# Attention in a fused block: the output copy moved behind a unit's fourth exponential, and the value products of its first two steps placed anew

**Trace summary.** One profiled execution on the slowest core, in us unless ns is written; L12 is line 12 of the kernel. 1 busy time (PEld: TensorE's weight loads), 2 busy tenths in 40 slices (PEclk: granted clock), 3 DMA queues, 4 the chain that ended last, 5 costly groups with the idle time before them and its releaser, 6 DMA issues.

```text
span 825.5 us, 17415 instructions
## 1 busy us (share of the span) xinstructions
PE 814.7 (99%) x7024; PEld 345.9 (42%) x7024; DVE 720.9 (87%) x888; ACT 630.5 (76%) x1156; POOL 104.1 (13%) x198
## 2 busy tenths in 40 slices
PE   7999999999999999999999999999999999999998
PEld 5665553333333333333333333333333333344666
DVE  4667789999999999999999999999999999955453
ACT  2342338998988898989988998999899888987231
POOL 4765420000000110000001100000011000003100
PEclk9999999999999999999999999999999999999999
DMA  5226231212212220202031302021312110001111
GB/s 155 71 68 215 93 136 56 52 43 52 46 37 56 69 72 25 66 16 67 15 81 44 82 15 67 19 63 32 79 50 73 43 40 15 16 28 44 41 39 39
DMA packets 29037, 47.95 MB, mean 58 GB/s; under 512 B 9613, under 2 KB 15757, under 8 KB 26909
## 3 DMA queue, kind: packets, MB, share of 16 engines
q1 hardware_dynamic: 28956, 46.84, 20.3%
HBM read 24.77 MB, written 21.76 MB: 56 GB/s over the span
## 4 chain that ended last, share of the span: by engine, by line
PE 92%; ACT 5%; DVE 1%; POOL 1%; DMA 1%; issue 0%; SPq 0%; DVEq 0%; POOLq 0%
PE ps_a L955 35%; PE ps_o L984 34%; PE ps_o L852 5%; PE ps_a L839 3%; PE ps_a L843 2%; PE ps_b L839 2%; ACT probs L586 2%; PE ps_b L843 2%; ACT o_sb L573 2%; PE ps_b L971 2%; PE ps_a L872 1%; PE ps_m L835 1%; PE ps_m L971 1%; PE ps_a L1051 1%; PE ps_o L877 1%; DMA wi<-wd_t 1%
## 5 line engine op out<-in xcount | busy, mean ns | idle before, releaser
L672 DVE TENSOR_REDUCE nmax<-ps_a 128x1 f32<-128x1024 f32 x512 | 612.1, 1220 | 17.0 <-PE ps_a L955 15.5
L586 ACT ACTIVATE probs<-ps_b 128x512 f32<-128x512 f32 x672 | 382.2, 598 | 41.2 <-PE ps_b L971 7.6
L955 PE MATMUL ps_a<-k_stack,q_stack 33*128 33x512 f32 x1024 | 364.7, 441 | 0.2 <-DVE hid L648 0.2
L984 PE MATMUL ps_o<-probs,v_all 128*9 128x256 f32 x4096 | 309.4, 381 | 0.6 <-ACT probs L586 0.6
L971 PE MATMUL ps_b<-q_stack,k_stack 35*128 35x512 f32 x672 | 270.4, 444 | 1.5
L955 PEld LDWEIGHTS ps_a<-k_stack,q_stack 33*128 33x128 f32 x1024 | 152.5, 184 | 211.4 <-DVE nmax L672 183.4
L586 ACT ACTIVATE probs<-ps_m 128x512 f32<-128x512 f32 x336 | 200.9, 598 | 19.5 <-PE ps_m L971 2.0
L971 PE MATMUL ps_m<-q_stack,k_stack 35*128 35x512 f32 x336 | 149.4, 445 | 0.8
L984 PEld LDWEIGHTS ps_o<-probs,v_all 128*9 128x9 f32 x4096 | 64.9, 88 | 179.0 <-ACT probs L586 90.6
L971 PEld LDWEIGHTS ps_b<-q_stack,k_stack 35*128 35x128 f32 x672 | 111.5, 184 | 11.1 <-ACT probs L586 10.2
L506 POOL CAST m_halves<-nmax 128x16 fp32r<-128x16 f32 x32 | 6.3, 198 | 528.1 <-DVE nmax L672 528.0
(11 more groups left out here) (76 smaller groups left out, 411.2 us busy)
## 6 DMA issues: line engine op xcount, KB each, us to landing
q_stack<-q_halves_scratch SPq DMA_DIRECT2D x64, 128.0 KB
k_stack<-k_halves_scratch SPq DMA_DIRECT2D x64, 128.0 KB
outputs_scratch<-o_sb SPq DMA_DIRECT2D x32, 256.0 KB, 2.1
k_halves_scratch<-parts SPq DMA_DIRECT2D x9, 512.0 KB, 3.8
q_halves_scratch<-parts SPq DMA_DIRECT2D x14, 256.0 KB, 2.5
gathered<-outputs_scratch SPq DMA_DIRECT2D x8, 256.0 KB, 3.6
gathered<-inverse_sums_scratch SPq DMA_DIRECT2D x8, 256.0 KB, 3.3
out<-x SPq DMA_DIRECT2D x7, 256.0 KB, 2.3
```

The costliest lines, as they stand in the source:

```text
L586: act.activation(probs[:, s % 2, h, :], score_banks[scores[u, s, k][0]], ACT.Exp, scale=SCALE_QK).then_inc(exp_done, 1)
L672: dve.tensor_reduce(nmax[:, half, j, a, t:t + 1], (bank or ps_a[j])[:, :, :], AX.XY, ALU.max, negate=True).then_inc(max_done, 1)
L955: mm = pe.matmul((bank or ps_a[j])[:, kh, :], q_stack[rows, c, half, a, q0:q0 + P], k_stack[rows, c, a, kh * 512:(kh + 1) * 512], start=Tr ...
L984: mm = pe.matmul(ps_o[VW * h:VW * h + DH + 1, cols], v_all[:, g // BG * KT + s, g % BG * GH + h, :], probs[:, s % 2, h, cols], start=(s == ...
```

**Starting point.**

| what | value |
|---|---|
| time, median of 3 runs | 827.3 us (826.81 to 827.37) |
| the profiled execution, its time and its span | 827.3 us, 825.5 us |
| TensorE matmuls, busy | 814.7 us (99%) |
| VectorE, busy | 720.9 us (87%) |
| ScalarE, busy | 630.5 us (76%) |
| row maxima (L672), 512 of them | 1220 ns each, 17.0 us idle before them |
| output copies (L573), 31 in the attention | 588 ns each, the first at 164.2 us, the last at 755.5 us |
| granted TensorE clock | 0.9 or more of full speed in every slice |

**Computes.**

```python
x = x + 0.5 * ffn(layernorm(x), w_gate, w_up, w_down)
x = x + attn(layernorm(x), qkv_w, qkv_b, out_w, out_b)
x = x + 0.5 * ffn(layernorm(x), w_gate, w_up, w_down)
# attn, per batch and head:
scores = einsum('bnhd,bmhd->bhnm', q, k) / sqrt(8)
out = einsum('bhnm,bmhd->bnhd', softmax(scores), v)
```

**Modification.** In every unit but the first and the last, `copy_o` of the unit before moves from behind the second exponential of the first step to behind the fourth. (In the last unit it stood there before.) The whole group of value products in the first step becomes two halves, one behind the second score pair and one behind the fourth. In the second step the first half goes behind the third score pair instead of the second. The inversion of the sums on VectorE, once in a batch and half, moves one step later.

```diff
-INVERT_STEP = 4
+INVERT_STEP = 5
...
-                        if u > 0 and (s, k) == ((0, 3) if u == LAST else (0, 1)):
+                        if u > 0 and (s, k) == (0, 3):
                             copy_o(u - 1)
...
-            def pv_behind(u, g, c, s, part):
-
-                if s > 0:
-                    pv(u, g, c, s - 1, part)
-                elif u == 0:
+            def pv_behind(u, s, part):
+
+                before = STEPS * u + s - 1
+                if before < 0:
                     fill(BLK // 2)
-                elif part == 0:
-                    pv_whole(u, s)
+                else:
+                    pv(before // STEPS, before % STEPS, part)
+
+            def first_half_behind(u, s):
+
+
+                return 2 if u > 0 and s == 1 else 1
...
                             rows_max(j, kh)
                             scores_b(u, c, half, s, k)
-                            if k == 1 and (z is None or z == 0):
-                                pv_behind(u, g, c, s, 0)
+                            if k == first_half_behind(u, s) and (z is None or z == 0):
+                                pv_behind(u, s, 0)
                         if z is None or z == 0:
-                            pv_behind(u, g, c, s, 1)
+                            pv_behind(u, s, 1)
                         else:
                             pv_whole(u, s)
```

More of the change, by code:

```diff
@@ L973, in scores_b, with pv @@
                           start=True, stop=True).then_inc(s_ready, 1)
-            def pv(u, g, c, s, part):
+            def pv(u, s, part):
                 if part == 0:
@@ L981, in pv @@
                         pe.wait_ge(o_copied, u)
+                g = u // 2
                 cols = slice(part * UQ // 2, (part + 1) * UQ // 2)
@@ L992, in pv_whole @@
                 for part in range(2):
-                    pv(before // STEPS, before // STEPS // 2, None, before % STEPS, part)
-            def pv_behind(u, g, c, s, part):
-                if s > 0:
-                    pv(u, g, c, s - 1, part)
-                elif u == 0:
+                    pv(before // STEPS, before % STEPS, part)
+            def pv_behind(u, s, part):
+                before = STEPS * u + s - 1
+                if before < 0:
                     fill(BLK // 2)
-                elif part == 0:
-                    pv_whole(u, s)
+                else:
+                    pv(before // STEPS, before % STEPS, part)
+            def first_half_behind(u, s):
+                return 2 if u > 0 and s == 1 else 1
             def last_qk(n):
@@ L1093, in _ @@
             for part in range(2):
-                pv(2 * GROUPS - 1, GROUPS - 1, 1, STEPS - 1, part)
+                pv(2 * GROUPS - 1, STEPS - 1, part)
             def second_hidden(n, c):
```

**Forecast.** TensorE was taken to set the pace, with 0.33 us lost at each of 30 boundaries. A net gain of 0.13 us at each makes 4 us: 827.3 - 4 = 823.3 us, range 819.0 to 827.6.

**Outcome.** Change in run time: +0.19%.

The changed kernel takes 828.62 us, median of 16 runs (828.33 to 829.12), against 827.06 us for 16 runs of the kernel before (826.76 to 827.40). The ratio is 1.0019, 95% interval 1.0013 to 1.0026: slower by 1.6 us. The profiled execution has a span of 826.8 us, where before it was 825.5.

What follows compares the result with a forecast made beforehand.

Steps and rivals of the forecast that it cites:

- What bounds the kernel, and what can be won: Attention stage: TensorE sets the pace, 1.21 us a half step; each of 30 unit boundaries loses 0.33 us, at most 9.9 us.
- The first step: First step at a unit's start: runs at 2.42 us; the copy starts 2.73 us behind its start and ends at 3.32.
- The wait for VectorE: Second step: third score pair, wanted near 3.05 us, waits for VectorE's reduction of its tile until 3.20 and starts at 3.22.
- the sum from the stalled pair to the next step: Second step: half group at 3.56 to 3.66 us instead of 3.4, next step 0.14 to 0.27 late; net gain 0.13 a boundary.
- The way to the other side: Third pair waits, drains alone, late tile stalls VectorE: 0.43 us lost a boundary instead of 0.33, 830.3 us; slower, chance 0.11.
- The copy: Output copy at a unit's start: starts 2.73 us behind the first step's start, ends at 3.32, before the half group's unstalled 3.4.

**Why the change made the kernel slower, and where the prediction failed.**

**The main cause.** The change takes away one stall of a unit's second step and puts another in its place. Before, a score pair waited there for an exponential that stood behind the output copy. That wait is gone. But now the third score pair stands one place earlier than it used to, ahead of the half group of value products, and overwrites a tile that VectorE is still reducing. It starts 0.25 us late, and the second step takes 2.80 us instead of the 2.42 of an undisturbed step. Before, it took 2.95, so 0.15 us are won. The first step, which with a whole group of value products took 2.22 us, takes 2.42 with two halves, so 0.20 us are lost. That makes 0.05 us more at each of 30 boundaries: 30 x 0.05 = 1.5 us, and 1.56 were measured. With the reduction of that one tile halved the kernel took 821.7 us instead of 828.6; with the same reduction halved two steps later it took 828.4.

**What bounds the kernel, and what can be won.** The prediction said that TensorE sets the pace with 1.21 us for a half step, that the old boundary loses 0.33 us, and that no more than 30 x 0.33 = 9.9 us can be won. For the order with half groups this held: with both the reduction and the copy halved, 29 of the 30 boundaries were free of their waits, the one read ran at 2.42 us a step, and the kernel took 818.07 us, 9.1 us less than before the change. But the 0.33 us are a net figure: the old second step lost 0.53 us, and the old first step, with its whole group, won 0.20. The change gives up those 0.20 us at every boundary. The prediction's sum holds them, in the first step at 2.42 us, but does not say so.

**The first step.** It was forecast at 2.42 us, and took 2.42. The copy was forecast 2.73 us behind the step's start, and came at 2.72 (421.91 - 419.19). The stall before the second step's second pair is gone, as forecast.

**The wait for VectorE.** The third pair was forecast 3.22 us behind the first step's start, held by the reduction of its tile. It came at 3.25 (422.44 - 419.19), 0.05 us behind the reduction's end. The mechanism was right, and its time within 0.03 us.

**The step that failed: the sum from the stalled pair to the next step.** The prediction put the half group 3.56 to 3.66 us behind the first step's start, against an unstalled place of 3.4, and the next step 0.14 to 0.27 us late, 0.20 in the middle. The half group came at 3.69 and the next step 0.38 us late. Three terms were too small. The pair was let go at 3.25 instead of 3.22: 0.03 us. A pair that starts after a wait and is followed by the half group takes 0.44 us (422.44 to 422.88); it was counted with 0.34 to 0.44, so it lies 0.05 above the middle. And the unstalled place of the half group is 3.32, not 3.4: 0.08 us. The reason is that the fourth pair, with a half group on either side, takes 0.43 us (423.43 to 423.86), where the prediction used the 0.33 of a pair that has a neighbour; in the run with both the reduction and the copy halved the half group starts at 417.74, 3.32 us behind 414.42. Together these are 0.16 of the 0.18 us that were missing. Measured from 3.32 the half group's delay is 0.37 us, and the step keeps all of it. So the 0.13 us that were to be won at a boundary became 0.05 lost, and 823.3 us became 828.6.

**The way to the other side.** The prediction named it: the third pair waits for VectorE and drains alone, the late tile stalls VectorE too, 0.43 us lost, 830.3 us. The first half of this mechanism is what happened, at 0.38 us. The late tile stalls VectorE too:

```profile
423.96 1.23 DVE L672 TENSOR_REDUCE nmax<-ps_a 128x1 f32<-128x1024 f32 x1 [0.37 <-PE ps_a L955]
```

But that stall delays nothing behind it: the third step, from 424.41 to 426.83, takes 2.42 us. The prediction gave a time within 0.2% of the kernel before, where the measured one lies (0.19% above), a chance of 0.16.

**The copy.** The prediction had it done before the half group wants to start, and it was: with half the copy left out the changed kernel took the same 828.62 us. But the copy was the next gate, close behind. It ends 3.31 us behind the first step's start, and a half group that waits for it starts 0.14 us later, at 3.45, where the unstalled place is 3.32; the prediction counted nothing for that. With the reduction alone halved this wait showed, and the second step took 2.57 us. With the half group back behind the second pair, so that no pair waited for VectorE, the kernel took 828.73 us, for the half group then came 0.37 us late, held by the copy; with the shorter copy as well it took 822.8. Either place costs the same, for two different reasons, so neither brings the gain.

Not tried: the moved copy with the whole group kept in the first step, so how much of the 0.20 us could be kept stays open; the moved inversion by itself, though the six steps behind a unit's second take 14.56 us in the mean before and 14.57 after, which leaves it about 0.1 us in all; a third buffer for the tiles that VectorE reduces, and another order of the `scores_a` and `scores_b` tiles in the second step, which would leave all the work in.

**What to carry to other kernels.**

An item that is moved earlier in an engine's order takes all of its own waits with it: look up, for each buffer that it writes, when the reader lets go of it, and count the delay through to the next point that is back on the pace. An engine that keeps up with the pace can still hold a buffer for a whole period of it: VectorE, 88% busy, reduces a tile for 1.23 us where a half step takes 1.21, so a writer that comes early finds the buffer taken. Where two waits end about 0.1 us apart, one can hide the other: halving the copy alone was worth 0.0 us here, halving the reduction alone 6.9, and halving the copy behind the reduction 3.6 more, so test them together and apart. And before a boundary's loss is called a stall, look at each of its steps: the 0.33 us here were a stall of 0.53 less 0.20 that the old order won, and a new order may give up what the old one won.

**What the runs showed of the hardware.**

- A score pair costs 0.24 us between two pairs (417.18 to 417.42 in the run with both the reduction and the copy halved), 0.33 us next to one half group (421.06 behind 420.74 in the changed kernel: 0.32) and 0.43 us between two of them (423.43 to 423.86). So each change between the two kinds of product costs about 0.1 us here. The pairs split the array by rows (33 and 35 rows each) and the half groups by columns (9 of them for each head). The Trainium skill, TensorEngine Tiling (Array Packing), under Key Properties, says that changing the tiling mode drains TensorE. The three spacings agree with it, but no run here changes the mode alone. The timeline of the run with both halved, around its half group:

```profile
417.18 0.39 PE L957 MATMUL ps_a<-k_stack,q_stack 33*128 33x512 f32 x1
...
417.42 0.39 PE L957 MATMUL ps_a<-k_stack,q_stack 33*128 33x512 f32 x1
...
417.74 0.62 PE L987 MATMUL ps_o<-probs,v_all 128*9 128x256 f32 x8
...
418.29 0.49 PE L957 MATMUL ps_a<-k_stack,q_stack 33*128 33x512 f32 x1
...
418.71 0.62 PE L987 MATMUL ps_o<-probs,v_all 128*9 128x256 f32 x8
```

- A half group that waits for ScalarE's copy starts 0.14 to 0.15 us behind the end of the copy's record (422.62 to 422.76 with the half group behind the second pair, 419.20 to 419.35 with the reduction halved, 419.76 to 419.90 with the half group behind the second pair and the copy halved), a score pair that waits for VectorE about 0.05 us behind the end of the reduction (422.39 to 422.44 in the changed kernel). The Trainium skill, Perfetto Trace Analysis, under "DVE / Act Engine Instruction", says that a record ends before the semaphore's update has reached the other engines, so some such time is to be expected; these rows agree, and the two sizes are this kernel's. Why the two differ was not tested.
- The chain that ended last changed from 92% TensorE to 63% VectorE while the time moved by 0.2%, and the kernel with 30 VectorE reductions halved in the third step took the same time. So here the chain's shares did not say which engine's work would pay if it were shorter: a reduction halved in the first step was worth 6.9 us, the same one in the third step 0.2.
